# Lam's four matmuls in a row with contiguous first loads, and the value product of two head pairs in every second even half step

## The edit

Start: the four lam units run one after another behind 18 fillers (26 before, and 5 more between); four fillers follow the first q and k. The first pair's scores stand ahead of the first v unit, not in its middle. The xt and first wv operands are laid out so that each load reads one contiguous block; the router's weights leave the `lc` load, and they, the identity and `cst` are loaded later.

Half steps 22 to 63: AV of two pairs is done at once where `i % 4 == 2`, and none where `i % 4 == 0`. The even pair uses the av bank, the odd pair the tr bank. For that q stays in b6 throughout, and v moves to the tr bank from unit 9 on; a v unit that follows a double AV waits until VectorE has read out both.

End of attention: wo units 22 and 23 both run in half step 65, ahead of AV 29 (unit 23 was in half step 66, behind it).

```diff
-Q_TR = 8
+Q_LATE = 8
+V_TR = 9
+PE_WO[65] = (22, 23)
+del PE_WO[66]
...
-            (B6_USERS if g < Q_TR else TR_USERS).append(("q", g))
+            B6_USERS.append(("q", g))
...
-            B6_USERS.append(("v", g + 1))
+            (B6_USERS if g + 1 < V_TR else TR_USERS).append(("v", g + 1))
...
+def av_pairs_at(i):
+    if U_DMA + 10 <= i < 64:
+        return ((i - 10) // 2, (i - 8) // 2) if i % 4 == 2 else ()
+    return (28,) if i == 64 else ()
+
+def in_tr(g):
+    return 7 <= g < 28 and g % 2 == 1
...
# first_qk
-            zeros(26)
+            zeros(18)
             e.wait_ge(sem["lc"], 16)
-            lam_unit(0)
-            zeros(5)
+            for s in range(4):
+                lam_unit(s)
+            e.wait_ge(sem["x0c"], 1)
             e.wait_ge(sem["wq0"], 16)
-            e.wait_ge(sem["x0c"], 1)
             q(0, 1)
-            lam_unit(1)
             e.wait_ge(sem["x0c"], 2)
             q(2, 3)
-            lam_unit(2)
             xt_ready(0, 2)
             q(4, 5)
-            lam_unit(3)
             e.wait_ge(sem["wk0"], 16)
             k(0, 1, 2, 3, 4, 5)
             xt_ready(0, 3)
             q(6, 7).then_inc(sem["b6_mm"], 1)
             k(6, 7).then_inc(sem["b7_mm"], 1)
+            zeros(4)
...
# v_unit
-            b6_bank(("v", m))
+            if m < V_TR:
+                b6_bank(("v", m))
+            else:
+                tr_bank(("v", m))
+                if av_pairs_at(2 * m - 2):
+                    e.wait_ge(sem["av_out"], av_pairs_at(2 * m - 2)[-1] + 1)
...
# av_pair
-            if g:
+            if in_tr(g):
+                v_done(e, g + 4, "out")
+            elif g:
                 e.wait_ge(sem["av_out"], g)
...
# TensorE's loop
-            if not odd and i >= U_DMA + 8 and i < 66:
-                av_pair((i - 8) // 2)
+            for p in av_pairs_at(i):
+                av_pair(p)
...
                 if g == 0:
+                    score_pair(0)
                     first_v(0)
-                    score_pair(0)
                     first_v(1)
...
# VectorE's loop, behind the two row_max
-            if not odd and i >= U_DMA + 8 and i < 66:
-                av_out(e, (i - 8) // 2)
+            for p in av_pairs_at(i):
+                av_out(e, p)
...
# operands
-    xt_d = nc.dram_tensor("xt", [4, 128, 4096], F32, kind="ExternalInput")
+    xt_d = nc.dram_tensor("xt", [16, 128, 1024], F32, kind="ExternalInput")
+    wv0_d = nc.dram_tensor("wv0", [2, 128, 1024], F32, kind="ExternalInput")
```

More of the change, by code:

```diff
@@ L29 @@
 SEM_NAMES = (
-    "cst", "lc", "c_id", "bout_in", "b2_in", "pos", "iota", "logpos", "h1", "small", "nmr_l", "nrm_l", "out_l",
+    "cst", "lc", "c_id", "bout_in", "b2_in", "pos", "iota", "logpos", "h1", "small", "wr_in", "nmr_l", "nrm_l", "out_l",
     "lam_mm", "lam", "lsh", "lsc0", "warm", "x0c", "v1_mm", "v1_out", "ln_set",
@@ L100, in build_nc @@
     x_d = nc.dram_tensor("x", [T, C], F32, kind="ExternalInput")
-    xt_d = nc.dram_tensor("xt", [4, 128, 4096], F32, kind="ExternalInput")
+    xt_d = nc.dram_tensor("xt", [16, 128, 1024], F32, kind="ExternalInput")
     wqk_d = nc.dram_tensor("wqk", [16, 128, 1024], F32, kind="ExternalInput")
-    wv_d = nc.dram_tensor("wv", [4, 128, 2048], F32, kind="ExternalInput")
+    wv0_d = nc.dram_tensor("wv0", [2, 128, 1024], F32, kind="ExternalInput")
+    wv_d = nc.dram_tensor("wv", [3, 128, 2048], F32, kind="ExternalInput")
     wo_d = nc.dram_tensor("wo", [4, 128, 2048], F32, kind="ExternalInput")
@@ L106, in build_nc @@
     cst_d = nc.dram_tensor("cst", [128, 160], F32, kind="ExternalInput")
-    lc_d = nc.dram_tensor("lc", [128, 200], F32, kind="ExternalInput")
+    wr_d = nc.dram_tensor("wr", [128, 64], F32, kind="ExternalInput")
+    lc_d = nc.dram_tensor("lc", [128, 136], F32, kind="ExternalInput")
     w1_d = nc.dram_tensor("w1", [32, 128, 1024], F32, kind="ExternalInput")
@@ L168, in build_nc @@
     iota = at("iota_sb", [64, 512], F32, offset=a_x1T + 16384)
-    lc = at("lc_sb", [128, 200], F32, offset=a_x1T + 18432)
+    lc = at("lc_sb", [128, 136], F32, offset=a_x1T + 18432)
     wl1col, bl1col, bl2col = lc[0:64, 128:129], lc[0:64, 129:130], lc[:, 130:131]
@@ L223, in sync_program @@
         xs_load(e, 0)
+        e.wait_ge(sem["wv0b"], 16)
         e.dma_start(identbf[:, :], ident_bf_d.ap()).then_inc(sem["c_id"], 16)
-        e.wait_ge(sem["wv0b"], 16)
-        e.dma_start(cst[:, :], cst_d.ap()).then_inc(sem["cst"], 16)
         for i in range(HS + 1):
@@ L239, in sync_program @@
                 e.wait_ge(sem["b7_out"], B7_AT[("k", i // 2)])
+                if i == 12:
+                    e.wait_ge(sem["lsc0"], 1)
+                    e.dma_start(lsc[:, 0:64], wr_d.ap()).then_inc(sem["wr_in"], 16)
+                    e.dma_start(cst[:, :], cst_d.ap()).then_inc(sem["cst"], 16)
                 if i == 14:
@@ L291, in xs_load @@
         e.dma_start(xring[:, n * 1024:n * 1024 + 1024],
-                    bass.AP(xt_d, n * 1024, [[4096, 128], [1, 1024]])).then_inc(sem[f"xs{n}"], 16)
+                    bass.AP(xt_d, n * 128 * 1024, [[1024, 128], [1, 1024]])).then_inc(sem[f"xs{n}"], 16)
     def p_dma(e, u):
@@ L323, in q_done, with v_done @@
     def q_done(e, g, what):
-        if g < Q_TR:
-            e.wait_ge(sem["b6_" + what], B6_AT[("q", g)])
+        e.wait_ge(sem["b6_" + what], B6_AT[("q", g)])
+    def v_done(e, m, what):
+        if m < V_TR:
+            e.wait_ge(sem["b6_" + what], B6_AT[("v", m)])
         else:
-            e.wait_ge(sem["tr_" + what], TR_AT[("q", g)])
+            e.wait_ge(sem["tr_" + what], TR_AT[("v", m)])
     def xt_load(e, s, n):
         o = (s % 2) * 4096 + n * 1024
-        e.dma_start(xT[:, o:o + 1024], bass.AP(xt_d, s * 128 * 4096 + n * 1024, [[4096, 128], [1, 1024]])).then_inc(
+        e.dma_start(xT[:, o:o + 1024], bass.AP(xt_d, (4 * s + n) * 128 * 1024, [[1024, 128], [1, 1024]])).then_inc(
             sem[f"xt{s % 2}{n}"], 16)
@@ L344, in wv_load @@
         e.dma_start(wqkvT[:, 16384 + n * 2048:16384 + n * 2048 + 2048],
-                    bass.AP(wv_d, n * 128 * 2048, [[2048, 128], [1, 2048]])).then_inc(sem[f"wv{n}"], 16)
+                    bass.AP(wv_d, (n - 1) * 128 * 2048, [[2048, 128], [1, 2048]])).then_inc(sem[f"wv{n}"], 16)
     def wv0_load(e, wh):
         e.dma_start(wqkvT[:, 16384 + wh * 1024:16384 + wh * 1024 + 1024],
-                    bass.AP(wv_d, wh * 1024, [[2048, 128], [1, 1024]])).then_inc(sem["wv0b" if wh else "wv0"], 16)
+                    bass.AP(wv0_d, wh * 128 * 1024, [[1024, 128], [1, 1024]])).then_inc(sem["wv0b" if wh else "wv0"], 16)
     def wo_load(e, n):
@@ L479, in q_unit @@
             s, p = divmod(g, 8)
[L480 to L484, removed]
+            b6_bank(("q", g))
             if s == 0:
@@ L489, in q_unit @@
                     xt_ready(s, cc // 2)
-                i = mm(q_ps, wqkvT[:, p * 1024 + cc * 128:p * 1024 + cc * 128 + 128], xT_at(s, cc, 0, 512), cc == 0, cc == 7)
-            i.then_inc(sem["b6_mm" if g < Q_TR else "tr_mm"], 1)
+                i = mm(b6_ps[:, :], wqkvT[:, p * 1024 + cc * 128:p * 1024 + cc * 128 + 128], xT_at(s, cc, 0, 512), cc == 0, cc == 7)
+            i.then_inc(sem["b6_mm"], 1)
         def zeros(n):
@@ L559, in v_unit @@
                         wqkvT[:, 20480 + cc * 512:20480 + cc * 512 + 512]
-                    i = mm(b6_ps[:, :], xT_at(s, cc, tt * 128, 128), wv, cc == 0, cc == 7)
-            i.then_inc(sem["b6_mm"], 1)
+                    i = mm(b6_ps[:, :] if m < V_TR else y_ps[0], xT_at(s, cc, tt * 128, 128), wv, cc == 0, cc == 7)
+            i.then_inc(sem["b6_mm" if m < V_TR else "tr_mm"], 1)
         def first_v(wh):
@@ L632, in av_pair @@
                     e.wait_ge(sem[f"pt{b}"], v)
-            if g:
+            if in_tr(g):
+                v_done(e, g + 4, "out")
+            elif g:
                 e.wait_ge(sem["av_out"], g)
-            e.wait_ge(sem["b6_out"], B6_AT[("v", 4 * n + 3 if n else 3 * (g // 2))])
+            v_done(e, 4 * n + 3 if n else 3 * (g // 2), "out")
             for c in range(2):
@@ L639, in av_pair @@
                         o = (n % 2) * 2048 + (2 * c + kb) * 512 + (g % 4) * 128 + hh * 64
-                        i = mm(ap(av_ps, 512, 64, 64 * hh, c * 256, (1, 256)), vtok[:, o:o + 64],
+                        i = mm(y_ps[0 if in_tr(g) else 1][64 * hh:64 * hh + 64, c * 256:c * 256 + 256], vtok[:, o:o + 64],
                                ap(pts, 8192, 128, 0, (2 * g + c) % 8 * 1024 + hh * 512 + kb * 128, (256, 2), (1, 128)),
@@ L778, in scalar_program @@
         e.wait_ge(sem["iota"], 1)
-        e.activation(h1[:, 0:512], iota[:, :], AF.Ln, bias=posb[0:64, 0:1], scale=1.0).then_inc(sem["logpos"], 1)
-        for s in range(1, 4):
+        for s in range(4):
             e.activation(h1[:, s * 512:s * 512 + 512], iota[:, :], AF.Ln, bias=posb[0:64, s:s + 1], scale=1.0).then_inc(sem["logpos"], 1)
         e.wait_ge(sem["lc"], 16)
-        e.wait_ge(sem["logpos"], 4)
         for s in range(4):
```

(34 more changed lines are left out.)

## The program it belongs to

```python
# x: (8, 2048, 1024); 16 heads of 64; 8 chunks of 256 tokens
qkv = x @ Wqkv.T;  q, k, v = split(qkv)
lam = sigmoid(relu(log(pos + 1) @ Wl1.T + bl1) @ Wl2.T + bl2)      # per head and token
scores = (q @ k.T) * 64**-0.5 * lam[key]                          # inside each chunk of 256
out = softmax(scores) @ v                                         # "AV" below
x = layernorm(x + out @ Wout.T + bout)
probs = softmax(x @ Wr.T)
h = gelu(x @ W1[7] + b1[7]);  y = (h @ W2[7] + b2[7]) * probs[:, 7]
x = layernorm(x + y)
```

## Baseline

| | |
|---|---|
| time, median of 3 runs | 738.69 us (738.68 to 740.15) |
| the profiled execution's own time | 740.98 us |
| its span, slowest core (7) | 739.4 us |
| spans of the other seven cores | 734.5 to 736.5 us |
| TensorE busy | 726.5 us, 98% |
| VectorE / ScalarE / GpSimd busy | 45% / 41% / 29% |
| share of the chain that ended last | TensorE 92%, DMA 3% |
| TensorE waits over 0.1 us on core 7 | 2.4 (exp, at 92.6 us), 2.0 (start), 0.8, 0.5, 0.3, 0.2 us |

### One profiled run, no edit

One profiled execution on the slowest core, in us unless ns is written; L12 is line 12 of the kernel. 1 busy time (PEld: TensorE's weight loads), 2 busy tenths in 40 slices (PEclk: granted clock), 3 DMA queues, 4 the chain that ended last, 5 costly groups with the idle time before them and its releaser, 6 DMA issues.

```text
span 739.4 us, 12342 instructions; the slowest of 8 cores (734.5 to 739.4 us)
## 1 busy us (share of the span) xinstructions
PE 726.5 (98%) x3835; PEld 335.6 (45%) x3835; DVE 333.6 (45%) x701; ACT 303.0 (41%) x793; POOL 214.0 (29%) x396
## 2 busy tenths in 40 slices
PE   8999989999999999999999999999999999999996
PEld 3655434444444444444444444444444444444443
DVE  1576656777777681540001433332000000787775
ACT  5677756567767664224335121221344332000001
POOL 9254756676565866003022000002100000000000
PEclk9999999999999999999999999999999999999999
DMA  8999996799789999429859444435940000343542
GB/s 143 171 164 190 182 148 117 136 190 189 145 149 172 178 204 189 122 72 181 175 87 142 142 142 172 145 140 149 181 69 0 1 1 1 114 159 129 168 158 100
DMA packets 103840, 100.12 MB, mean 135 GB/s; under 512 B 75488, under 2 KB 75744, under 8 KB 103776
## 3 DMA queue, kind: packets, MB, share of 16 engines
q1 hardware_dynamic: 88656, 69.70, 37.9%
q0 software_dynamic: 14832, 28.84, 25.9%
q10 hardware_dynamic: 288, 0.79, 0.5%
HBM read 85.15 MB, written 25.17 MB: 149 GB/s over the span
## 4 chain that ended last, share of the span: by engine, by line
PE 92%; DMA 3%; ACT 1%; issue 1%; DVE 1%; POOL 1%; DVEq 0%; ACTq 0%; POOLq 0%; SPq 0%
PE b_ps L456 37%; PE sc_ps L456 32%; PE tr_ps L456 13%; PE av_ps L456 10%; DMA wqkvT<-wv 2%; DMA pts<-pex 1%; PE tr_ps L622 1%; ACT pex L898 1%; POOL pex L397 0%; DVE bns L1044 0%; DVE nm L1002 0%; POOL xT L332 0%; DVE nm L1006 0%; ACT xring L877 0%; POOL wqkvT L336 0%
## 5 line engine op out<-in xcount | busy, mean ns | idle before, releaser
L456 PE MATMUL sc_ps<-x1T,w1h 128*128 128x512 bf16 x1024 | 223.3, 379 | 0.0
L456 PEld LDWEIGHTS sc_ps<-x1T,w1h 128*128 128x128 bf16 x1024 | 99.9, 98 | 120.8 <-issue 1.1
L397 POOL TENSOR_SCALAR pex<-pex,rr 128x256 bf16<-128x256 bf16 x256 | 117.3, 475 | 98.4 <-DVE rr L975 98.1
L898 ACT ACTIVATE pex<-sc_ps,nm 128x256 bf16<-128x256 f32 x256 | 118.2, 483 | 66.0 <-DVE nm L1006 60.8
L456 PE MATMUL b_ps<-xT,wqkvT 128*128 128x512 bf16 x320 | 76.2, 381 | 0.3 <-ACT vtok L920 0.2
L893 ACT ACTIVATE hT<-sc_ps,cst_sb 128x512 bf16<-128x512 f32 x64 | 43.6, 687 | 74.1 <-PE sc_ps L456 74.1
L456 PE MATMUL b_ps<-woT,aoT 128*128 128x512 bf16 x256 | 60.3, 379 | 0.0
L456 PE MATMUL b_ps<-wqkvT,xT 128*128 128x512 bf16 (+2 forms) x288 | 58.9, 349 | 0.5 <-DMA wqkvT<-wv 0.5
L456 PE MATMUL b_ps<-w2h,hT 128*128 128x512 bf16 x256 | 56.6, 379 | 0.0
L898 ACT ACTIVATION_READ_ACCUMULATOR pex<-sc_ps,nm 128x1 f32 x256 | 55.1, 215 | 0.0
L1113 DVE SCALAR_TENSOR_TENSOR xres<-tr_ps,p,xres 128x512 f32<-128x512 f32 x4 | 3.0, 746 | 113.2 <-PE tr_ps L456 113.2
(11 more groups left out here) (134 smaller groups left out, 823.0 us busy)
## 6 DMA issues: line engine op xcount, KB each, us to landing
z1d<-xring SPq DMA_DIRECT2D x18, 512.0 KB, 3.3
w1h<-w POOLq DMA_DIRECT2D x32, 256.0 KB, 5.5
w2h<-w POOLq DMA_DIRECT2D x32, 256.0 KB, 17.9
xres<-z1d SPq DMA_DIRECT2D x16, 512.0 KB, 4.0
xring<-z1d SPq DMA_DIRECT2D x16, 512.0 KB, 4.0
z1d<-xres SPq DMA_DIRECT2D x14, 512.0 KB, 2.9
xring<-x SPq DMA_DIRECT2D x10, 512.0 KB, 5.8
wqkvT<-wqk POOLq DMA_DIRECT2D x16, 256.0 KB, 29.1
```

What stands on the lines that cost most here:

```text
L397: k = e.tensor_scalar(q, q, rr[:, (u % 2) * 4 + j:(u % 2) * 4 + j + 1], 1.0, ALU.mult, ALU.mult)
L456: return e.matmul(out, lhsT, rhs, start=start, stop=stop, skip_group_check=True)
L898: return e.activation(pex[:, (u % 4) * 1024 + j * 256:(u % 4) * 1024 + j * 256 + 256], sc_ps[:, (u % 2) * 1024 + j * 256:(u % 2) * 1024 + ...
```

## Measured

About level: a run takes 0.22% more time than it did.

The changed kernel took 741.03 us (median of 18 runs) against 739.03 us for the kernel before (18 runs too): ratio 1.0022, 95% interval 1.0012 to 1.0032. It is a little slower. The profiled execution took 743.5 us, its slowest core (1) spans 742.0 us; the middle of the eight core spans is 738.45 us, against 735.65 us before.

A forecast was written before the change was run, and what follows sets the result against it. The prediction took TensorE, busy for 98% of the span, as the bound: 738.7 - 0.8 - 1.4 - 0.8 + 5.2 = 740.9 us, with 740.6 likeliest as VectorE's order may leave slack, range 736.4 to 742.2.

The forecast's parts named there:

- The main cause: Attention, double steps: the v unit must wait for VectorE to read out both AVs, 5.2 us on in all.
- Which half steps wait: Double steps with wo work ahead and a v unit behind, half steps 26 to 58: nine waits.
- The size of that wait: v due at 215.23 us, second readout ending near 215.8: 0.55 to 0.6 us each, nine times, 5.2 us on.
- the start's term: Kernel start: scores run in the wait for the first v weights; with somewhat quicker loads, 0.8 us off, an estimate.
- The other half of that step: Kernel start: lam in a row doesn't bring the first v weights sooner; no separate size given.
- The two small gains: Attention: 11 changeovers of 0.13 us saved, 1.4 us off; AV 29 no longer waits for a readout, 0.8 us off.
- The rival outcome: Double steps: VectorE frees the tr bank just before v, no wait, 735.7 us; faster by over 0.2% had chance 0.25.

## Afterwards

### Why the prediction was nearly right in its sum, and not in its terms

The forecast was 740.6 us, within 736.4 to 742.2; measured were 741.03 us, slower than before by 0.22% (0.12% to 0.32%).

**The main cause** of the slower kernel is the one named in the forecast. A half step with two AVs puts the second one's result in the PSUM bank that the next v unit writes, and VectorE reads it out only behind its layer-norm work and both row maxima. The v unit stands still nine times, in all 6.8 us from start to start. With VectorE reading both AVs out before the second row maxima, and nothing else touched, the kernel took 734.25 instead of 741.03 us. With one AV per half step again and the banks left as changed it took 735.69 us.

**Which half steps wait** was right: nine, those with wo work ahead and a v unit behind. In half step 22, with no wo unit ahead, VectorE is done in time, and the trace has no wait there.

**The size of that wait was too small.** The forecast had 0.55 to 0.6 us each, 5.2 us in all; measured were mostly 0.70 us, 6.8 us in all. The sum took the second readout's end as the moment when v starts. In the trace that end comes 5.55 us after the half step's start, as forecast (5.56), but v starts 0.15 us behind it; and once the loss was 1.16 us, where VectorE stood still for 0.44 us ahead of a layer-norm instruction.

**The step that failed is the start's term: "with somewhat quicker loads", 0.8 us for the whole of it.** The trace of before showed TensorE waiting 0.5 us for the first v weights on one core and up to 1.3 us on others, and I took their landing at 20.3 us as nearly fixed, whatever the loads' layout. It wasn't: they landed 13.4 instead of 16.0 us after issue, and the first v unit started at 17.4 to 18.8 us. The other half of that step held: lam in a row with the loads as before brought them hardly sooner (15.45 us after issue). The whole start alone took the kernel from 739.11 to 735.77 us, 3.3 us (2.5 us in the middle span), where 0.8 was forecast. Neither half does it alone: with the loads alone 738.34 us, as fillers and interleaved lam units keep TensorE back; with the order alone 739.95 us, as TensorE comes early, waits 1.3 to 1.9 us for the first k weights on seven cores, and on five cores runs at a lower granted clock (0.66 to 0.85 over 10 us). The two halves pay only together.

**A wait was missed.** q now ends in the b6 bank, which wo unit 20 uses in half step 63. ScalarE reads the last q out behind four exps, so wo stands still for 1.15 us. With single AVs in the new banks the wait is still there (1.4 us), so it comes from the banks. The forecast looked at who follows v in the tr bank, and not at who follows q in b6.

**The two small gains were right**: 0.12 us saved for each pair of AVs (0.13 forecast), 1.3 us over eleven; and AV 29 no longer waits (0.85 us start to start, 0.8 forecast). The Trainium skill, "TensorEngine Tiling (Array Packing)", Key Properties, says that changing the tiling mode drains TensorE. The trace is in line with that, though it has no record of the drain itself: AV (weights of 128 by 64) costs 0.46 us ahead of another AV and 0.54 to 0.56 us ahead of a full-width matmul.

The terms as measured: start -2.5, changeovers -1.3, AV 29 -0.85, readout waits +6.8, half step 63 +1.15: +3.3 us, against +2.65 us in the middle span and +2.0 us in the time of the slowest core. The four terms behind the start add up to 5.8 us, and a core without other waits took 5.7 us longer there. Not in the list are the 0.5 us by which the feed-forward part is shorter; their cause wasn't looked into. The time is read from the slowest of eight cores; in the kernel before that core stands further above the middle (737.6 against 735.5 us) than in the changed one (739.3 against 738.15 us), medians of the executions. In the two profiled executions the slowest core is the one where TensorE waited 2.0 or 2.4 us for softmax exps that a late DMA transpose held up, and then ran 16 matmuls at a granted clock of 0.67 (5.31 instead of 3.63 us in the changed kernel). Whether that is so in the other executions isn't shown. The two large errors of the forecast, 1.7 to 2.5 us at the start and 2.8 us in the waits, had opposite signs. That is why the sum came out well; it isn't evidence for the terms.

**The rival outcome**, VectorE freeing the bank just in time, was given 735.7 us. The reordered kernel, where that is so, measured 734.25 us: lower, mainly as the start gives more.

### What to carry to other kernels

Before two products are put side by side to save a changeover, go through the next user of each bank they write and add up what the reading engine has to do before the readout: here a changeover of 0.12 us bought a wait of 0.70 us, and an order of four instructions on an engine that is 45% busy turned +0.2% into -0.7%. When a buffer changes its role, do that for every later user, the odd one at the end too. At the start of this kernel a landing time wasn't fixed by the bytes alone, and order and loads had to change together: neither alone gave a gain clear of the noise.

### What the runs showed of the hardware

The same 4 KB rows in the same number landed sooner when each load's 128 rows stood next to each other in device memory than with 16 KB from row to row (8 KB for the v weights): with the new order in both kernels, the median landing of the first v weights went from 15.45 to 13.75 us after issue, with a range over the cores of 14.3 to 16.9 and 12.9 to 14.4, one execution each. All six traced kernels with the new layouts have medians of 12.9 to 13.75 us, the two without 15.45 and 16.0. The cause inside the memory wasn't looked into. The Trainium skill, "DMA: Bandwidth & Descriptors", Latency and other measured facts, reports lower rates at row pitches of large powers of two, from 512 KiB up, and advises to pad them or to lay tiles out contiguously. The result here points the same way at 8 and 16 KB; no run measures a rate by pitch.

TensorE's clock fell after waits of 1.3 to 2.0 us, though not each time. With the order alone, on core 0, it waited 0.64 and 1.68 us for loads within 3 us, and the ten matmuls behind took 3.91 instead of 2.33 us, at a mean granted clock of 0.83 over 10 us, so for a part of them at 1.2 instead of 2.4 GHz. On core 2 of the same execution the waits were 1.56 and 1.38 us, and the ten matmuls took 2.32 us at a granted clock of 1.00; so the sum of the waits alone doesn't decide. In the changed kernel one wait of 2.0 us was followed by 16 matmuls in 5.31 instead of 3.63 us. The single waits of 0.5 to 1.0 us in the attention part left no such trace: the matmuls behind them keep their 1.89 us.
